# Layer normalisation in two halves of eight tiles, in a four-layer graph network on one core

### Which function is being tuned?

```python
def _layernorm(x, axis=-1, eps=1e-05):
    m = jnp.mean(x, axis=axis, keepdims=True)
    v = jnp.var(x, axis=axis, keepdims=True)
    return (x - m) / jnp.sqrt(v + eps)
...
x = x + _L0_gnn_ref(adj, _layernorm(x, axis=-1), ...)
x = x + _L0_ffn_ref(_layernorm(x, axis=-1)[None], ...)[0]
...
x = x + _L3_gnn_ref(_layernorm(x, axis=-1), adj, ...)
x = x + _L3_ffn_ref(_layernorm(x, axis=-1)[None], ...)[0]
```

### What does the change do?

The seven normalisations of `norm` work in two halves of eight tiles. VectorE takes statistics, aggregates and adds epsilon for tiles 0 to 7, then for tiles 8 to 15; GpSimd does a power of eight columns for each half; VectorE waits for the first power before tile 0 and for the second before tile 8. In g0 the two mask tiles come after both halves' statistics.

```diff
-    for stage, n in dict(stats=T, veps=1, rstd=1, xn=T, xnt_ps=T, xnt=NC).items():
+    for stage, n in dict(stats=T, veps=2, rstd=2, xn=T, xnt_ps=T, xnt=NC).items():
...
-                pool.wait_ge(*at(f"{ph}.veps", 1))
                 if ph == "g0":
                     pool.wait_ge(*at("ident", 1))
-                nc.gpsimd.tensor_tensor(RSTD[:], VEPS[:], MHALF[:], ALU.pow).then_inc(S(f"{ph}.rstd"), 1)
+                for k in range(2):
+                    own = slice(k * TH, (k + 1) * TH)
+                    pool.wait_ge(*at(f"{ph}.veps", k + 1))
+                    nc.gpsimd.tensor_tensor(RSTD[:, own], VEPS[:, own], MHALF[:, own], ALU.pow).then_inc(S(f"{ph}.rstd"), 1)
...
-                for t in range(T):
-                    last = V.bn_stats(STATS[:, t, :], X[:, t, :])
-                    last.then_inc(S(f"{ph}.stats"), 1)
-                for t in range(T):
-                    dve.wait_ge(*at(f"{ph}.stats", t + 1))
-                    last = V.bn_aggr(MV[:, t, :], STATS[:, t, :])
-                link(last)
-                V.tensor_scalar(VEPS[:], MV[:, :, 1], EPS, None, ALU.add).then_inc(S(f"{ph}.veps"), 1)
+                for k in range(2):
+                    own = slice(k * TH, (k + 1) * TH)
+                    for t in range(k * TH, (k + 1) * TH):
+                        V.bn_stats(STATS[:, t, :], X[:, t, :]).then_inc(S(f"{ph}.stats"), 1)
+                    for t in range(k * TH, (k + 1) * TH):
+                        dve.wait_ge(*at(f"{ph}.stats", t + 1))
+                        last = V.bn_aggr(MV[:, t, :], STATS[:, t, :])
+                    link(last)
+                    V.tensor_scalar(VEPS[:, own], MV[:, own, 1], EPS, None, ALU.add).then_inc(S(f"{ph}.veps"), 1)
                 if ph == "g0":
                     masks(2)
-                dve.wait_ge(*at(f"{ph}.rstd", 1))
                 for t in range(T):
+                    if t % TH == 0:
+                        dve.wait_ge(*at(f"{ph}.rstd", t // TH + 1))
                     V.tensor_scalar(XN[:, t, :], X[:, t, :], MV[:, t, 0:1], RSTD[:, t:t + 1], ALU.subtract, ALU.mult).then_inc(S(f"{ph}.xn"), 1)
```

### Where does the old version spend its time?

The page is one execution under the profiler, slowest core; times in us unless marked ns, Lnnn a source line. Parts: engine busy times, 40 slices in busy tenths (PEclk is TensorE's granted clock), DMA queues, the critical chain, the costliest instruction groups (busy, mean ns, idle before and its releaser), DMA issues.

```text
span 1072.0 us, 16046 instructions
## 1 busy us (share of the span) xinstructions
PE 815.4 (76%) x4933; PEld 602.7 (56%) x4933; DVE 616.6 (58%) x1734; ACT 408.3 (38%) x738; POOL 293.2 (27%) x389
## 2 busy tenths in 40 slices
PE   3778877763699579849999749948988817994797
PEld 2335666653499534436777534537977714443575
DVE  5985678876587456452333452655544464755565
ACT  1416556652366256203334210104544305630232
POOL 2133454455343100010000010665777710001000
PEclk9989998877799779956999958967999957996699
DMA  7649993799994000000000002136998420000001
GB/s 248 234 177 322 350 355 110 217 336 344 357 356 159 16 1 0 1 20 1 21 20 20 4 1 89 35 107 184 285 285 228 132 79 1 0 1 11 3 18 50
DMA packets 88704, 138.69 MB, mean 129 GB/s; under 512 B 11985, under 2 KB 35647, under 8 KB 86592
## 3 DMA queue, kind: packets, MB, share of 16 engines
q1 hardware_dynamic: 84032, 133.44, 38.8%
q0 software_dynamic: 4096, 4.25, 1.2%
q10 hardware_dynamic: 512, 0.20, 0.1%
HBM read 64.87 MB, written 77.15 MB: 132 GB/s over the span
## 4 chain that ended last, share of the span: by engine, by line
PE 57%; DVE 17%; POOL 9%; issue 6%; DMA 6%; ACT 4%; SPq 1%; POOLq 0%; ACTq 0%; DVEq 0%
PE ps L811 11%; PE ps L985 8%; PE ps L994 8%; PE ps L759 5%; PE ps L714 3%; POOL arena L553 3%; PE ps L827 3%; DMA y_by_token<-arena,x_normed 3%; PE ps L662 2%; PE ps L930 2%; PE ps L700 2%; PE ps L938 2%; DVE arena L1399 2%; PE ps L801 2%; DVE ln_stats L1264 2%
## 5 line engine op out<-in xcount | busy, mean ns | idle before, releaser
L714 PE MATMUL ps<-arena 128*128 128x198 bf16 (+1 forms) x1024 | 110.0, 266 | 38.6 <-DVE arena L1401 22.6
L1736 DVE SCALAR_TENSOR_TENSOR x_residual<-ps,arena,x_residual 128x128 f32<-128x128 f32 x256 | 72.1, 344 | 103.9 <-PE ps L994 103.9
L714 PEld LDWEIGHTS ps<-arena 128*128 128x128 bf16 x1024 | 95.8, 105 | 54.2 <-issue 26.6
L811 PE MATMUL ps<-arena 128*128 128x512 f32 x256 | 114.5, 610 | 12.1 <-DVE arena L1510 12.1
L1074 ACT ACTIVATE x_normed<-arena 128x1024 bf16<-128x1024 f32 x80 | 89.3, 1151 | 82.9 <-DVE arena L1399 55.6
L994 PEld LDWEIGHTS ps<-arena 128*128 128x128 f32 x768 | 96.4, 193 | 30.3 <-issue 29.6
L1181 ACT ACTIVATE arena<-ps,arena 128x512 f32<-128x512 f32 x96 | 66.0, 688 | 113.6 <-PE ps L985 113.0
L614 POOL DMA_INDIRECT y_by_token<-arena,x_normed x96 | 94.4, 983 | 38.0 <-issue 22.3
L985 PE MATMUL ps<-x_normed_t,arena 128*128 128x512 f32 x192 | 96.6, 615 | 1.6 <-DVE x_residual L1721 1.6
L994 PE MATMUL ps<-arena 128*128 128x128 f32 x768 | 96.7, 276 | 0.0
L1510 DVE SCALAR_TENSOR_TENSOR arena<-arena,small,mask_t 128x2048 f32<-128x2048 f32 x32 | 75.1, 2351 | 35.6 <-PE ps L811 35.6
(11 more groups left out here) (290 smaller groups left out, 1368.1 us busy)
## 6 DMA issues: line engine op xcount, KB each, us to landing
x_by_expert<-blank_rows SPq DMA_DIRECT2D x32, 2064.0 KB, 23.5
arena<-in_f_w SPq DMA_DIRECT2D x96, 257.0 KB
mask_t<-in_adjt SPq DMA_DIRECT2D x7, 1024.0 KB, 5.9
arena<-x_by_expert SPq DMA_DIRECT2D x96, 64.5 KB
arena<-in_adjt SPq DMA_DIRECT2D x5, 1024.0 KB, 6.2
arena<-in_f_wr SPq DMA_DIRECT2D x1, 4112.0 KB, 18.9
x_normed<-in_adjt SPq DMA_DIRECT2D x4, 1024.0 KB, 4.8
arena<-in_f_wr SPq DMA_DIRECT2D x2, 1028.0 KB, 18.2
```

The costliest lines, as they stand in the source:

```text
L714: last = mm(PS[:, 4 * half + i // 2, (i % 2) * 198:(i % 2 + 1) * 198], M1[:, j % M1R, i * P:(i + 1) * P], VH[:, j, h, :, :] if isinstance( ...
L811: last = mm(PS[:, c, :], XV[:, j, :], QT[:, j % 2, c * CH:(c + 1) * CH], start=(j == 0), stop=(j == T - 1))
L1736: last = V.scalar_tensor_tensor(X[:, tt, :], PS[:, 4 + s % 2, t * P:(t + 1) * P], M["cmb"][:, tt, bass.ds(2 * q + b, 1)], X[:, tt, :], ALU ...
```

### What were the times without the change?

| | |
|---|---|
| median time of three runs | 1075.68 us |
| profiled execution, its own time | 1073.73 us |
| its span | 1072.0 us |
| busy share: TensorE, VectorE, ScalarE, GpSimd | 76%, 58%, 38%, 27% |
| chain that ended last: TensorE, VectorE, GpSimd, issue, DMA | 57%, 17%, 9%, 6%, 6% |
| granted TensorE clock, mean | 0.863 |
| power of `rstd` (L505), 7 instructions | 21.4 us busy, mean 3064 ns |

### What did the forecast say?

The prediction took a serial chain between VectorE and GpSimd, not either engine's throughput, as the bound. Savings of 14.3, 0.4 and 1.2 us, sum 15.9, lead from 1075.68 to about 1059.8; it predicted 1060 us, range 1056.5 to 1065.

### Faster or slower?

Change in run time: -1.4%.

The changed kernel took 1060.51 us (median of six runs, 1057.82 to 1064.56) against 1075.24 us of the kernel before (six runs, 1069.27 to 1077.82): 0.9856 of its time, with a 95% interval of 0.9823 to 0.9889. The profiled execution has a span of 1058.6 us at a mean granted clock of 0.871 (0.863 before).

What follows compares the result with a forecast made beforehand.

Steps and rivals of the forecast that it cites:

- What a power of eight columns costs: GpSimd's power in the normalisation: about 0.4 us fixed plus 0.16 a column, so 1.68 us for eight columns.
- The added wait and addition: VectorE in each halved normalisation: one more aggregate wait and one small add, some 0.2 us.
- The saving of one normalisation: Normalisation ahead of the second expert block: with both powers hidden, 2.85 us are saved.
- The second power: Same normalisation: runs from near 463.1 to 464.75 us, barely hidden beside eight first tiles lasting until 465.0.
- that five stretches keep the whole: Both normalisations of blocks one and three and the attention's of block two keep the full saving: 14.3 us.
- The strongest rival: Less idle time lowers TensorE's granted clock from 0.863 to 0.83, adding 24 us, giving 1084; any slower result 0.01.
- The term for f0: First feed-forward: it meets a weight load whose start does not move, so only 1.2 us is credited.
- The term for g0: First attention: its power already hides beside the masks, VectorE waiting 0.71 us; less added work, 0.4 us saved.
- The milder rival: Powers run slower beside VectorE, as 3.84 us beside masks against 2.96, costing some 0.4 us a layer; no separate chance.

### Why was the prediction right, and which of its terms were not?

(g0 and f0 to g3 and f3 are the attention and feed-forward parts of the four layers, layers 0 to 3.) The prediction was 1060 us; 1060.5 was measured, and 1064.5 when the same kernel was timed again. Its range, 1056.5 to 1065, held both. That the first timing came within 1 us is in part luck: in its trace g1 kept 4.3 us and f0 2.5, more than was forecast for them, while g3 kept 0.4 and g0 0.1.

**The main cause is the power of the normalisation leaving the serial path, on both of its sides.** Before, VectorE stood idle for about 3.0 us in six normalisations while GpSimd did one power of 16 columns. After, no normalised tile waits for a power, and the first one comes 4.6 us after the first statistics where it came at 7.5. Runs that leave one side of the overlap out bear this: with VectorE waiting for both powers (only the overlap beside the statistics left) the kernel took 1067.5 us; with all statistics first and the power in two (only the overlap beside the normalised tiles left) it took 1068.9; with the statistics in halves but one power after them 1080.9; beside them the changed kernel took 1064.5 and the kernel before 1075.1. The whole times show that each overlap gains something; that each alone gains less than both is read from the way to the first tile, 6.4 and 6.2 us against 4.6, since the intervals of the whole times of these three kernels overlap.

**What a power of eight columns costs** was worked out as 1.68 us, from the costs of sixteen, four and two. It took 1.64 to 1.75 in the six normalisations after g0 (1.84 at most when run again). **The added wait and addition** were put at 0.2 us and measured 0.22 to 0.23. **The saving of one normalisation** was put at 2.85 us and was 2.88 to 2.94. The second power was said to hide barely: it ended 0.13 to 0.22 us before VectorE began the tiles that need it, and 0.03 to 0.04 before when traced again.

**The term that was mis-sized: that five stretches keep the whole, 14.3 us.** The way to the first tile lost 5 x 2.9 = 14.7 us there, but in the traces those stretches kept less: taken as the mean of two traces of the kernel before (one with three writes of the queue moved) and three of the changed one (likewise one), they shrank from 711.4 to 700.9 us, by 10.5. g2 with f2 kept 3.1 us and f3 3.0, but g1 2.4, f1 1.8 and g3 0.3. In g3 the cause is the granted clock. The 32 score products after the normalisation of g3 took 4.75 us before at 0.76 and 6.99 us after at 0.50, that is wholly at 1.2 GHz; TensorE had idled 7.2 us before g3's transposes then and 4.2 us now. When the changed kernel was traced again they took 5.26, but the large products took 58.05 us in place of 56.62 (at 0.95 and not 0.97) and the last ones 5.47 in place of 3.83 (at 0.69 and not 1.00), and g3 again won nothing (96.9 us). The strongest rival, that less idle time lowers the mean granted clock to 0.83 and costs 24 us, did not happen: the mean was 0.871 against 0.863, and 0.867 to 0.874 over the twelve runs of the changed kernel. The clock acts inside the stretches, by 2 to 4 us in one. The same g1 of the kernel before took 101.1 us in one trace and 97.0 in the other (with three writes of the queue moved). Of the six cases of g1 and g3 in the changed kernel's traces, three had the score products wholly at 1.2 GHz (7.0 us) and three had them at 5.2 to 5.3 but the last products at 5.5 in place of 3.8. So all six came out at 96.3 to 96.9 us, and never at the 93.9 that 96.8 less 2.9 would be; whether the changed kernel is bound to this, or it is chance, stays open. The Trainium skill (TensorE: Matmul & The Clock Gate, Part 1) says that the clock has these two levels and that the moment of the step varies between executions of one kernel; the traces agree, with 6.99 and 5.26 us for the same products of the same kernel.

**The term for f0, 1.2 us, was right in kind and varies.** It was argued that f0 then meets a load whose start does not move. The load does take over: f0 ends 67.2 to 67.3 us after its weights have landed in all three traces of the changed kernel. With a landing 21.6 us after its start f0 kept 2.5 us (91.3 to 88.8), a part of which may be TensorE's clock (0.98 before and 1.00 after, from the landing on); with one at 28.9 us it took 96.1, longer than before. With three writes taken from in front of the load in both kernels the landing came at 21.4 and 21.6 us, hardly earlier than in their first traces (22.0 and 21.6), and the distance between the kernels was 15.3 us. The load still landed 18.3 to 18.6 us after its own issue, so those three writes do not set the early landing. Over the eight traces the landing was between 21.4 and 28.9 us; what part of the difference between the two gains, 14.7 us in the first timing and 10.6 in the second, is owed to it was not measured.

**The term for g0, 0.4 us, was wrong at the end.** The first tile came 0.57 us sooner, and the stretch took 253.7 us against 253.8: what was won was given back behind it. The chain of waits runs there through mask instructions, a load of the adjacency matrix (6.2 us before, 5.7 after) and products at either clock level; which of them gave it back was not separated. The 0.1 us left is inside the spread of g0 (253.5 to 254.6 us in the five traces of both kernels).

**The milder rival, powers slowed beside VectorE at 0.4 us a layer,** did not happen where it counted: beside the statistics 1.64 to 1.70 us, beside the normalised tiles 1.66 to 1.75, and 1.84 when run again. In g0 one did take 2.73 us, off the path.

### What carries over to other kernels?

A short instruction on another engine between two passes of the busy one was worth nearly its full duration here (2.9 of 2.96 us on the way to the first tile) when the pass was split, because each half of it fitted under the other engine's work. With only the overlap before the normalised tiles, or only the one beside them, the way shortened by 1.1 and 1.3 us of the 2.9: one side was less than half the gain. Before summing such gains over stretches, look for what starts at the same time and does not move: in f0 a load of weights became the limit as soon as the compute path was shortened. Differences under about 4 us in a stretch full of TensorE work are to be read with its granted clock beside them, and over more than one trace.

### What did the runs show of the hardware?

In g0 the second power of eight columns took 2.73 us against 1.67 for the first. The timeline of the changed kernel:

```profile
17.82 1.67 POOL L507 TENSOR_TENSOR ln_rstd<-ln_var_eps,minus_half 128x8 f32<-128x8 f32 x1 [14.33 <-DVE ln_var_eps L1273]
...
19.87 1.23 DVE L1255 TENSOR_SCALAR mask_t<-mask_t 128x2048 bf16<-128x2048 int32 x1
20.04 2.73 POOL L507 TENSOR_TENSOR ln_rstd<-ln_var_eps,minus_half 128x8 f32<-128x8 f32 x1 [0.55 <-DVE ln_var_eps L1273]
...
21.50 1.22 DVE L1255 TENSOR_SCALAR mask_t<-mask_t 128x2048 bf16<-128x2048 int32 x1
```

It was issued beside a mask instruction of VectorE that ended at 21.10, and ended at 22.77: 1.67 us after it, its own length. The same 1.67 us stands in all four traces of kernels with halves and two powers, and with all statistics first and the power in two it is the first power that took 2.72 and ended 1.67 us after the mask. (The power of sixteen columns ended 2.8 us after the mask in the kernel before, where others took 2.90 to 2.96.) So it seems to have stood still until the mask was written, and not to have run slower. The Trainium skill (SBUF — State Buffer, "Who interferes with whom") describes such an exclusive lock between GpSimd and those VectorE instructions that use both ports: the one that issues first has it for its whole instruction, and the other blocks fully. For the first mask instruction the trace agrees. For the second it does not: it started at 21.50, inside the power, and took 1.22 us, no longer than the first one's 1.23. Beside the statistics there was nothing of the kind: 1.64 to 1.70 us.
